# Expert blocks of 32 rows whose rows carry their weight and their target place, in an attention and mixture-of-experts kernel

## What was changed

- A row of slot_x now has 130 numbers: the token's values, its target place (token x 8 + rank) and its weight. GpSimd builds these rows in the attention loop (`rows`, `places`) and scatters two rows-of-128 in every step instead of 3, 4, 3, 3, 3 in five of eight steps.
- A block has 32 slots. 1184 blocks make 74 groups of 16 blocks; a group still has 512 rows. The gate products are 16 of 32 rows each, the down products 16 that each write 32 partitions.
- Weights: VectorE copies 12 of a group's 16 matrices and ScalarE 4. w_b has 2 buffers of 16 matrices instead of 4 of 4.
- ScalarE multiplies each output row by its weight while it empties PSUM. GpSimd scatters the rows to tok_y by their target place, 4 indirect DMAs a group. SyncE then loads each tile of 128 tokens in one piece, and VectorE sums the eight rows in three halving adds.
- block_y and its zero fill are gone, slot_x has fewer rows, and 80 instead of 90 experts' weights are loaded after attention, without waits between.

```diff
-NBLK = T * TOPK // P + E
-GB = 4
+HB = 32
+NQ = P // HB
+NBLK = T * TOPK // HB + E
+RW = 4
+GB = RW * NQ
 RING = 4
-YR = 4
-E_EARLY = 90
-SEQ_BLK = SEQ * TOPK // P
-COMBINE_FROM = 14
+WR = 2
+YR = TB
+ROW = D + 2
+E_EARLY = 80
+SEQ_BLK = SEQ * TOPK // HB
 NGRP = NBLK // GB
-CLEAR = NBLK // 8
+TURNS = NGRP // RING
+REST = NGRP % RING
+LAG = 6
+FIRST = (E + SEQ_BLK) // GB
+CLEAR = -(-NBLK * HB // (16 * P))
+CLEAR_A = 5
 BC = -(-NBLK // P)
-TURNS = NGRP // RING
-SCAT = [3, 4, 3, 3, 3]
-SCAT_G = 6
+WIN = 3
+TILES = [(jp + j) * NQ + q for jp in (0, 2) for q in range(NQ) for j in (0, 1)]
+SCAT = 2
+SCAT_G = 7
 def build(nc, x, wq, wk, wv, wo, bo, rwT, ebias, wgd, wgsT, wdsT, out):
-    slot_x = nc.dram_tensor("slot_x", [NBLK * P, D], F32).ap()
-    block_y = nc.dram_tensor("block_y", [NBLK * P, D], F32).ap()
+    slot_x = nc.dram_tensor("slot_x", [CLEAR * 16 * P, ROW], F32).ap()
...
         yg = sb("yg", [P, YR, TOPK, D])
         blk_i = sb("blk_i", [P, NBLK], I32)
...
-        w_b = sb("w_b", [P, RING, GB, INTER + D])
-        hs = sb("hs", [INTER, 2, 4 * P])
+        to_u = sb("to_u", [P, RING, RW], U32)
+        h_b = sb("h_b", [P, 2, GB // 2, HB])
+        w_b = sb("w_b", [P, WR, GB, INTER + D])
...
             sp.wait_ge(s["x1_ok"], B)
             sp.wait_ge(s["xb_ok"], B)
             with sp.Fori(0, E_EARLY // 10) as i:
-                sp.wait_ge(s["we_in"], 16 * i + 16 * ((E - E_EARLY) // 10))
                 sp.dma_start(w_all[:, bass.ds(10 * i, 10)], wgd[:, bass.ds(10 * i, 10)]).then_inc(s["we_in"], 16)
...
+            def load_group(n, r, first):
                 if not first:
-                    sp.wait_ge(s["xt2_ps"], n - RING + 1)
-                sp.dma_start(xb[:, r], xv[bass.ds(n, 1)].rearrange("o p b d -> (o p) b d")).then_inc(ld[r], 16)
+                    sp.wait_ge(s["y_ok"], n - RING + 1)
+                sp.dma_start(xb[:, r], xv[bass.ds(n, 1)].rearrange("o p k d -> (o p) k d")).then_inc(ld[r], 16)
...
+            def load_y(b):
+                if isinstance(b, int):
+                    for r in range(RING):
+                        sp.wait_ge(back[r], 64 * b + 64 * -(-(FIRST - r) // RING))
+                    wait(sp, s["ys_ok"], TB * b)
+                else:
+                    sp.reg_mov(held[sp], 64 * b + 64 * -(-FIRST // RING))
+                    sp.reg_mov(held_ys, TB * b)
+                    sp.wait_ge(consts, 5)
+                    for r in range(RING):
+                        sp.wait_ge(back[r], held[sp])
+                    sp.wait_ge(s["ys_ok"], held_ys)
+                    sp.wait_ge(consts, 5)
+                for i in range(TB):
+                    sp.dma_start(yg[:, i].rearrange("p k d -> p (k d)"),
+                                 yv[bass.ds(TB * b + i, 1)].rearrange("o p f -> (o p) f")).then_inc(yld[i], 16)
+            def store_out(b):
+                for i in range(TB):
+                    sp.wait_ge(s["acc_ok"], TB * b + (i + 1))
+                    sp.dma_start(ov[bass.ds(TB * b + i, 1)].rearrange("o p d -> (o p) d"), acc[:, i, :]).then_inc(sto[i], 16)
             for r in range(RING):
...
+            def hidden_place(i):
+                j, q = divmod(i, NQ)
+                c = j // 2 * NQ + q
+                return slice(j % 2 * INTER, (j % 2 + 1) * INTER), slice(c * HB, (c + 1) * HB)
+            def transposes(n, r):
                 par = r % 2
-                pe.wait_ge(ld[r], 16 * (it + 1))
+                pe.wait_ge(ld[r], (n - r) * 16 // RING + 16 if isinstance(n, int) else 4 * (n - r) + 16)
                 wait(pe, s["xt2_ok"], n - 1)
-                for i in range(GB):
-                    m = pe.transpose(psT[:, par, i * P:(i + 1) * P], xb[:, r, i, :], ident[:])
+                for i in range(RW):
+                    m = pe.transpose(psT[:, par, i * P:(i + 1) * P], xb[:, r, i, 0:D], ident[:])
                 m.then_inc(s["xt2_ps"], 1)
-            def gates(r, n):
+            def gates(n, r):
                 par = r % 2
                 pe.wait_ge(s["xt2_ok"], n + 1)
                 pe.wait_ge(s["w_cp"], n + 1)
+                pe.wait_ge(s["wa_cp"], n + 1)
                 wait(pe, s["h_ok"], n - 1)
-                for i in range(GB):
-                    half = slice(i % 2 * INTER, (i % 2 + 1) * INTER)
-                    m = pe.matmul(psS[half, par, i // 2 * P:(i // 2 + 1) * P], w_b[:, r, i, 0:INTER], xbT[:, par, i, :],
-                                  start=True, stop=True)
+                for i in TILES:
+                    half, cols = hidden_place(i)
+                    m = pe.matmul(psS[half, par, cols], w_b[:, r % WR, i, 0:INTER],
+                                  xbT[:, par, i // NQ, i % NQ * HB:(i % NQ + 1) * HB], start=True, stop=True)
                 m.then_inc(s["g_ps"], 1)
-            def downs(r, n):
+            def downs(n, r):
                 par = r % 2
                 ps = ((psY, psVM), (psO, psA))[par]
-                pe.wait_ge(s["h_ok"], n + 1)
-                wait(pe, s["y_ok"], n - 1)
-                for i in range(GB):
-                    half = slice(i % 2 * INTER, (i % 2 + 1) * INTER)
-                    m = pe.matmul(ps[i % 2][:, 0, i // 2 * P:(i // 2 + 1) * P], h_b[half, par, i // 2, :], w_b[half, r, i, INTER:],
-                                  start=True, stop=True)
+                wait_apart(pe, s["y_ok"], n - 1)
+                wait_apart(pe, s["h_ok"], n + 1)
+                for i in TILES:
+                    half, cols = hidden_place(i)
+                    j, q = divmod(i, NQ)
+                    m = pe.matmul(ps[j % 2][q * HB:(q + 1) * HB, 0, j // 2 * D:(j // 2 + 1) * D],
+                                  hidden[half, par, cols], w_b[half, r % WR, i, INTER:], start=True, stop=True)
                 m.then_inc(s["y_ps"], 1)
...
+            def outputs(n, r, first):
                 act.wait_ge(s["y_ps"], n + 1)
                 if not first:
-                    act.wait_ge(sty[par], 8 * (n - par))
-                for k in range(2):
-                    m = act.copy(y_b[:, par, k::2, :], ((psY, psVM), (psO, psA))[par][k][:, 0, 0:GB // 2 * P].rearrange("p (a d) -> p a d", d=D))
+                    act.wait_ge(back[r], 16 * (n - r))
+                act.copy(to_u[:, r, :], xb[:, r, :, D])
+                for k in range(RW):
+                    m = act.activation(y_b[:, r, k, :], ((psY, psVM), (psO, psA))[r % 2][k % 2][:, 0, k // 2 * D:(k // 2 + 1) * D],
+                                       ACT.Copy, scale=xb[:, r, k, D + 1:D + 2])
                 m.then_inc(s["y_ok"], 1)
-            act.wait_ge(s["yfill"], 16 * (CLEAR // 2))
-            def store_y(r, n):
-                par = r % 2
-                act.wait_ge(s["y_ok"], n + 1)
-                act.dma_start(block_y.rearrange("(n b p) d -> n p b d", b=GB, p=P)[bass.ds(n, 1)].rearrange("o p b d -> (o p) b d"),
-                              y_b[:, par]).then_inc(sty[par], 16)
...
+            def weights_of(n, r):
+                for i, e in enumerate(experts_of(act, n, 12, 4)):
+                    m = act.copy(w_b[:, r % WR, 12 + i, :], w_all[:, bass.ds(e, 1), :].rearrange("p o i -> p (o i)"))
+                m.then_inc(s["wa_cp"], 1)
...
+            def rows(i, n):
+                wait_apart(pool, scat[i], 16 * TOPK * (n - 1))
+                wait_apart(pool, s["xi_ok"], TB * (n - 1) + i + 1)
+                pool.tensor_scalar(xrow[:, i, :, D], xrow[:, i, :, D], float(SEQ * TOPK), None, ALU.add).then_inc(s["xi_ok"], 1)
+                wait_apart(pool, s["ln2_xn"], TB * n)
+                if i == 1:
+                    wait_apart(pool, s["xk_ok"], n)
+                pool.tensor_copy(xrow[:, i, :, 0:D], (xn2[:, 0, :], xn2_kept[:])[i].unsqueeze(1).broadcast_to([P, TOPK, D])).then_inc(s["xs_ok"], 1)
+            def places(i, n):
+                wait_apart(pool, s["wr_ok"], n)
+                wait_apart(pool, scat[i], 16 * TOPK * (n - 1))
+                pool.tensor_copy(slot_p[:, i, :], slot_u[:, i, :]).then_inc(s["sp_ok"], 1)
+                pool.tensor_copy(xrow[:, i, :, D + 1], w_new[:, i, :]).then_inc(s["sp_ok"], 1)
...
                 k = (g - SCAT_G) % G
-                if k < len(SCAT) and seq(b, 2 if g >= SCAT_G else 3):
+                lag = 2 if g >= SCAT_G else 3
+                i = k // (G // TB)
+                if seq(b, lag):
+                    n = b - lag + 1
                     if k == 0:
-                        wait_apart(pool, s["su_ok"], b - 1)
-                        wait_apart(pool, s["xs_ok"], b - 1)
+                        places(0, n)
                         pool.wait_ge(s["zfill_a"], 16)
                         if not isinstance(b, int) or b > 3:
-                            pool.wait_ge(s["zfill_b"], 16 * (CLEAR // 4))
-                    k0 = sum(SCAT[:k])
-                    for n in range(k0, k0 + SCAT[k]):
-                        i, j = n // TOPK, n % TOPK
```

(198 more changed lines are left out.)

160 lines of the change are left out of this document (65 added, 95 removed).

## The program it belongs to

```python
x = x + attention(layernorm(x))          # x: 16 sequences x 256 tokens x 128, 16 heads of 64
h = layernorm(x)                         # 4096 tokens
top_w, top_idx = top_k(sigmoid(h @ router_w.T + expert_bias), 8)    # 160 experts
top_w = 2.5 * top_w / (sum(top_w) + 1e-9)
routed = sum over the 8 of  top_w * (silu(h @ w_gate[e].T) @ w_down[e].T)   # gate 128 -> 64, down 64 -> 128
shared = silu(h @ w_gate_shared.T) @ w_down_shared.T
out = x + routed + shared
```

## Baseline

| quantity | value |
|---|---|
| median of 3 runs | 1329.33 us (1319.81 to 1329.35) |
| profiled execution, its time and its span | 1320.87 us, 1319.6 us |
| busy TensorE / VectorE / ScalarE / GpSimd | 898.4 / 798.3 / 700.8 / 736.3 us |
| attention ends, experts begin, last expert product (from the timeline) | about 720, 787 and 1140 us |
| indirect DMAs of GpSimd | 256 into slot_x, 256 out of block_y |
| DMA traffic | 165.56 MB |
| mean granted TensorE clock | 0.847 of full speed |

### Profiler output for the unedited kernel

How to read it: one execution, slowest core, us unless ns; L and a number is a source line. 1 busy time by engine, 2 the same in 40 slices (tenths; PEclk the granted TensorE clock), 3 DMA queues, 4 the chain that set the end, 5 groups by cost and what they waited for, 6 DMA issues and landing times.

```text
span 1319.6 us, 28039 instructions
## 1 busy us (share of the span) xinstructions
PE 898.4 (68%) x7674; PEld 694.4 (53%) x7674; DVE 798.3 (60%) x2423; ACT 700.8 (53%) x2061; POOL 736.3 (56%) x989
## 2 busy tenths in 40 slices
PE   5999988988898899889996388882566656100000
PEld 4787777776776777677774156661444444000000
DVE  5579888888888788888986433330344434533332
ACT  5888777777777677777774116761433334100000
POOL 2335776667666756776676540007244444777773
PEclk9999999999999999999998659996777767555555
DMA  9604340223332223122211638884565655322221
GB/s 281 275 15 157 151 161 25 85 113 124 121 117 115 95 115 123 48 87 83 77 56 62 218 132 233 248 241 116 155 170 166 170 165 163 88 60 58 56 58 35
DMA packets 150774, 165.56 MB, mean 125 GB/s; under 512 B 13264, under 2 KB 125840, under 8 KB 150736
## 3 DMA queue, kind: packets, MB, share of 16 engines
q1 hardware_dynamic: 79440, 104.26, 23.3%
q0 software_dynamic: 16384, 33.59, 9.0%
q10 hardware_dynamic: 54912, 27.27, 7.1%
HBM read 64.41 MB, written 100.66 MB: 125 GB/s over the span
## 4 chain that ended last, share of the span: by engine, by line
issue 24%; PE 22%; DVE 19%; another core or an unknown queue 10%; DMA 8%; ACT 8%; POOL 6%; DVEq 2%; ACTq 1%; POOLq 0%
DMA block_y<-y_b 7%; PE psS L379 4%; ACT p_sb L627 4%; DVE negmax L1055 3%; POOL slot_x L793 3%; PE psY L368 3%; PE psT L429 2%; PE psO L414 2%; DVE acc L1146 2%; DVE qk_lo L1060 2%; PE psS L572 2%; POOL yg L816 2%; PE psT L562 2%; ACT y_b L688 1%
## 5 line engine op out<-in xcount | busy, mean ns | idle before, releaser
L816 POOL DMA_INDIRECT yg<-block_y,tok_idx x256 | 245.8, 960 | 276.0 <-DMA block_y<-y_b 132.9
L768 POOL TENSOR_SCALAR p_sb<-p_sb,rinv 128x256 f32<-128x256 f32 x384 | 188.9, 505 | 200.5 <-DVE rinv L1045 198.1
L793 POOL DMA_INDIRECT slot_x<-xn_src,slot_u x256 | 255.6, 998 | 78.6 <-issue 76.1
L627 ACT ACTIVATE p_sb<-psS,negmax 128x256 f32<-128x256 f32 x512 | 236.0, 477 | 34.2 <-DVE negmax L1055 33.5
L1135 DVE COPY w_b<-w_all 128x192 f32 x416 | 82.9, 261 | 211.7 <-PE psVM L583 97.6
L1055 DVE TENSOR_REDUCE negmax<-psS 128x2 f32<-128x512 f32 x256 | 164.2, 682 | 52.9 <-remote 25.4
L270 ACT COPY pT_sb<-psT 128x512 f32<-128x512 f32 x256 | 142.0, 615 | 33.0 <-remote 22.8
L414 PE MATMUL psO<-pT_sb,v_sb 128*64 128x256 f32 x1024 | 139.4, 393 | 22.6 <-ACT pT_sb L270 21.9
L429 PE MATMUL psT<-ident,p_sb 128*128 128x128 f32 x1024 | 139.1, 279 | 3.8 <-POOL p_sb L768 3.8
L429 PEld LDWEIGHTS psT<-ident,p_sb 128*128 128x128 f32 x1024 | 114.0, 142 | 30.1 <-issue 19.2
L572 PE MATMUL psS<-xbT,w_b 128*64 128x128 f32 x832 | 78.8, 317 | 73.9 <-ACT xbT L673 43.1
(11 more groups left out here) (163 smaller groups left out, 2199.2 us busy)
## 6 DMA issues: line engine op xcount, KB each, us to landing
block_y<-zero SPq DMA_DIRECT2D x26, 1024.0 KB
xb<-slot_x SPq DMA_DIRECT2D x104, 256.0 KB
block_y<-y_b ACTq DMA_DIRECT2D x104, 256.0 KB
w_all<-in_wgd_dram SPq DMA_DIRECT2D x16, 960.0 KB
slot_x<-zero SPq DMA_DIRECT2D x1, 13312.0 KB, 47.8
slot_x<-zero SPq DMA_DIRECT2D x13, 1024.0 KB
slot_x<-xn_src,slot_u POOLq DMA_INDIRECT x256
yg<-block_y,tok_idx POOLq DMA_INDIRECT x256
```

What stands on the lines that cost most here:

```text
L627: act.activation(p_sb[:, (g - 1) % 2, h, qt, :], psS[:, h, qt * SEQ:(qt + 1) * SEQ], ACT.Exp, bias=negmax[:, (g - 1) % 2, h, qt:qt + 1], s ...
L768: pool.tensor_scalar(pq, pq, rinv[:, (g - 1) % 2, k // 2, k % 2:k % 2 + 1], 1.0, ALU.mult, ALU.mult).then_inc(s["pn_ok"], 1)
L793: pool.indirect_dma_start(slot_x, bass.IndirectOffsetOnAxis(ap=slot_u[:, i, j:j + 1], axis=0), xn2_src[:, i, :], None).then_inc(s["scat"], 16)
L816: pool.indirect_dma_start(yg[:, r, k, :], None, block_y, bass.IndirectOffsetOnAxis(ap=tok_idx[:, par, r, k:k + 1], axis=0)).then_inc(gat[r ...
```

## A guess before measuring

The prediction took alternating weight copies and expert products as the new limit, 6.5 us a group. Start of the experts 787, 74 groups 481 and the end 18 sum to 1286 us, 8 times in 10 within 1210 and 1372.

## On the chip

The kernel now needs 8.5% more time.

The kernel became slower: 1439.82 us in the median of 10 runs (1437.02 to 1440.97) against 1328.40 us for the kernel before (10 runs, 1319.81 to 1333.17). The ratio is 1.085, with a 95% interval of 1.082 to 1.087. The profiled execution has a span of 1436.2 us and a mean granted clock of 0.759.

A forecast was written before the change was run, and what follows sets the result against it.

The forecast's parts named there:

- the price of the scatters: Expert stage: four scatters a group at 1.24 us each, 5.0 us, a floor of 367 us for the stage.
- the clock of a stage with pauses: TensorE in the expert stage: with pauses between products, the clock was taken as 0.69, making 2.2 us of products 3.2.
- The alternation: Expert stage: with two weight buffers, copies and products take turns, 3.2 us each, some 6.5 us a group.
- The products: TensorE, each expert group: 32 narrow gate and 32 down passes, 2.2 us at full clock, 3.2 us at 0.69.
- the way to a slower kernel that the prediction named: Narrow products don't overlap, 4.7 us at clock 0.7: 8 us a group, kernel 1397 us; chance slower by over 1% 0.25.
- Attention: Stage before the experts: should hardly move, so that the experts still start near 787 us.
- The new work itself: GpSimd in attention: two row builds of 1,024 elements a sequence, about 2 us each, 65 us in all.
- the 200 us that GpSimd waited for rinv: GpSimd in attention: 200.5 us of waiting, set against the 65 us of new row builds.
- Copies: VectorE, each expert group: 12 weight matrices copied in 2.6 us, 3.2 us with wait and register loads.
- The time after the last group: End of the kernel: scatter, load, sum and store, an estimated 18 us.
- The old tail: End of the old kernel: the last 180 us, GpSimd's gathers alone with TensorE idle, would be removed.

## Looking back

### Why the prediction was wrong

**The main cause.** Four indirect DMAs of GpSimd a group hold TensorE up while they run. The down products, 1.11 us without them, take 3.07 us in the median with them, and the copies of the next weights wait for the last down product. With the same rows stored by plain DMAs of SyncE, in the order of the groups instead of at their target places, a group took 6.27 us in the median instead of 8.33 and the kernel 1304.2 us instead of 1439.8 (about 1449 on the chip of that run, an estimate). From the first silu to the last, the groups took 451.3 us instead of 596.7, 145 us less. The two profiled executions differ by 133 us, because in the kernel with plain stores the first silu comes 2 us later and the time after the last is 36 us instead of 25. Direct DMAs that kept GpSimd just as long, 4.7 us a group, gave 6.30 us a group.

**The step that failed** is the price of the scatters. The prediction took four scatters a group, at 1.24 us each, as a floor of 5.0 us for GpSimd, under the 6.5 us that it expected of copies and products, and so as free. The size was right, 1.26 us from one to the next, but they were not beside the path: they made a group 8.17 us in the mean. They were the difference between 1304 us and 1440. That 1304 is so close to the forecast of 1286 is partly luck: with plain stores the experts began 24 us later than forecast and the time after the last product was 34 us instead of 18, while the groups took 22 us less.

**It could have been seen in the trace before.** The old kernel's experts took 2.1 us a group in the median until GpSimd began its gathers at 891.8, and 4.4 us in the mean after that. In the 40 slices of the page before, TensorE is 8 tenths busy in the four slices from 759 us on, 2 tenths in the one in which the gathers begin (891 to 924), and 5 to 6 in the next six. The old kernel's timeline:

```profile
887.34 0.66 PE L572 MATMUL psS<-xbT,w_b 128*64 128x128 f32 x8 [0.67 <-ACT xbT L673]
...
889.16 0.66 PE L572 MATMUL psS<-xbT,w_b 128*64 128x128 f32 x8
...
891.79 1.01 POOL L816 DMA_INDIRECT yg<-block_y,tok_idx  x1 [111.80 <-DMA block_y<-y_b]
...
896.15 0.66 PE L572 MATMUL psS<-xbT,w_b 128*64 128x128 f32 x8 [0.26 <-issue]
...
915.12 0.58 ACT L673 COPY xbT<-psT 128x512 f32<-128x512 f32 x1 [5.58 <-remote]
...
915.84 1.12 PE L572 MATMUL psS<-xbT,w_b 128*64 128x128 f32 x8 [12.05 <-issue]
...
930.55 0.94 POOL L816 DMA_INDIRECT yg<-block_y,tok_idx  x1 [0.30 <-issue]
...
935.42 0.38 ACT L679 ACTIVATE h_b<-psS 128x256 f32<-128x256 f32 x1 [19.71 <-remote]
```

The silu at 935.42 needs the gates that ended at 896.81 (896.15 + 0.66); those at 915.84 belong to the next group. So it starts 38.6 us after its gates, and 3.9 us after GpSimd's last gather of that run ended; gathers had been going all the time. ScalarE itself stood idle for the last 19.7 us of it. The prediction read the low clock of the window from 900 to 1000 (0.69) and took it for the clock of a stage with pauses, without asking what made the pauses: a wait of 19.7 us for a "remote" signal on a kernel of one core, and a product with 12 us of "issue" ahead of it, which began as soon as ScalarE had copied its rows (915.12 + 0.58), a copy that a "remote" signal had held up too. The change moves such DMAs from partly behind the experts to all of them beside the experts, four in every group.

**The alternation was right.** Two weight buffers make copies and products take turns. The forecast was 3.2 us of copies and 3.2 of products, 6.5 a group; without the scatters it measured 3.31 (2.35 and the 0.96 before them), 1.85 and 1.11, together 6.27. That the turns are the next limit is shown by a change of the order alone: with plain stores, and the down products put ahead of the gates, a group took 4.25 us and the kernel 1195.3 us.

**The products were right in sum, by two errors.** The forecast took 2.2 us at full clock and a clock of 0.69. Measured were 1.85 and 1.11 us, about 3.0, at a clock of 0.50. That the two errors cancel is luck. The narrow products do share the array: in the expert stage's first down products, eight start within 0.04 us (817.88 to 817.92). The Trainium skill, "TensorE: Matmul & The Clock Gate", Part 3, says that small tiles run at the same time in different parts of the array; the trace agrees for these tiles of 64 x 32, 32 of which took 1.11 us at 0.42 us each. So the way to a slower kernel that the prediction named, narrow products that don't overlap and 8 us a group, has the right size and the wrong cause. (Its 3.4 us at a clock of 0.7 are 4.9 us, where it wrote 4.7.)

**Attention did not stay where it was.** The forecast left the start of the experts at 787; the first copy of weights is at 808.8. Attention's last output product starts at 736.1 instead of 717.7. What the first copy then waited for was the last of GpSimd's row scatters into slot_x, which starts at 803.8 instead of 777.4: VectorE was idle for 10.55 us until it had landed, where before it waited 1.03 us for a product of TensorE. After attention's last output product GpSimd still had 40 of these scatters to issue, instead of 35. The groups by line between 120 and 700 us show new waits for GpSimd, which now builds rows and issues two scatters in every step. After:

```profile
L465 PE MATMUL psT<-ident,p_sb 128*128 128x128 f32 x816 | 109.8, 277 | 22.3 <-POOL p_sb L814 22.2
...
L906 DVE TENSOR_SCALAR xn<-x_res,mv,rs 128x128 f32 (+1 forms) x48 | 20.6, 473 | 41.2 <-POOL rs L804 41.2
```

Before:

```profile
L429 PE MATMUL psT<-ident,p_sb 128*128 128x128 f32 x836 | 113.3, 279 | 2.8 <-POOL p_sb L768 2.8
...
L860 DVE TENSOR_SCALAR xn<-x_res,mv,rs 128x128 f32 (+1 forms) x52 | 17.6, 378 | 0.3 <-POOL rs L758 0.3
```

TensorE waits 22.3 us instead of 2.8 for p_sb of GpSimd, VectorE 41.2 us instead of 0.3 for rs, and in the same 580 us TensorE gets through 816 of these transposes instead of 836. The new work itself was sized about right: the 32 row copies of 1,024 elements and the small operations around them keep GpSimd busy for 59 us, where the forecast had 65. It still cost time: the 200 us that GpSimd waited for rinv were no reserve, for the new work stands in its queue ahead of things that others wait for. This was read from the two traces; no run took the row builds out alone.

**Small terms.** Copies: 12 in 2.33 us, forecast 2.6. The time after the last group: 23 us, forecast 18. The old tail did go, as forecast: TensorE's last expert product ends 23 us ahead of the end (1412.9 of 1436.2), and ended 179 us ahead of it before (1140.8 of 1319.6).

**What stays open** is how an indirect DMA of GpSimd holds TensorE. The runs show that direct DMAs of GpSimd and of SyncE don't do it. The direct ones also wrote to consecutive rows, so the index and the scattered places are not told apart; whether indirect ones to consecutive rows hold TensorE too wasn't tried. Splitting the scatters in two pairs was tried with a wait that was fulfilled too early, so what spacing would bring is not known.

### What to carry to other kernels

Work on an engine off the path is free only if it leaves the other engines alone: before moving indirect DMAs of GpSimd beside a stage of small products, look in the old trace for a place where both already ran together, and compare it with one where they didn't. A wait for a "remote" signal on one core, or long "issue" ahead of products, is a cost to be explained before a clock or a mean from that window is used. And idle time of an engine in a loop is a reserve only for work that can stand behind everything that others wait for.

### What the runs showed of the hardware

- While GpSimd works through back-to-back indirect DMAs of 128 rows (0.96 us and 0.30 us of issue each), TensorE pauses in the middle of a row of products, 0.3 to 1.2 us at a time, and the signal of a finished product reaches ScalarE late: 1.7 to 2.6 us after the product with four DMAs in all but a few groups, and in one case 38.6 us (896.81 to 935.42; ScalarE was ready for it at 915.7) with a long row of gathers. Of 72 groups, 19 have silu within 0.12 us of the fourth DMA's end, and 50 have it 0.6 to 1.1 us after a DMA's end. Signals of VectorE to TensorE came through meanwhile after 0.1 us.
- It does not come every time. In the kernel after, the shared expert's last products ran beside a full row of scatters into slot_x (774 to 805 us), and VectorE got their signals after 0.2 us. In the kernel before, in the same stage and beside the same kind of scatters, two such signals came 3.1 and 4.9 us after their product (770.21 + 2.07 = 772.28 for the first). What makes the difference is open.

```profile
770.21 2.07 PE L527 MATMUL psT<-wds_sb,hs 64*128 64x128 f32 x8
...
775.42 0.69 DVE L1116 TENSOR_TENSOR x_res<-psT,x_res 128x512 f32 x1 [6.19 <-remote]
```

- Eight direct DMAs of GpSimd in a row, 4.64 us in the median, did not hold TensorE up. The Trainium skill, "DMA: Bandwidth & Descriptors", section "SWDGE vs HWDGE vs iDMA", says that GpSimd writes the descriptors of its direct and its indirect DMAs alike by software. By that alone both kinds should do the same to TensorE, and here they didn't: 6.30 against 8.33 us a group.
- The chain of waits and the busy shares hide this: it shows as "remote" of ScalarE, as "issue" of TensorE, and as VectorE's wait for the last down product.
